# Sigmoid attention: keys on partitions for the scores, context as the stationary side of the output product

**Profile.** The page is one execution under the profiler, slowest core; times in us unless marked ns, Lnnn a source line. Parts: engine busy times, 40 slices in busy tenths (PEclk is TensorE's granted clock), DMA queues, the critical chain, the costliest instruction groups (busy, mean ns, idle before and its releaser), DMA issues. The chain is left out here.

```text
span 4190.3 us, 102801 instructions
## 1 busy us (share of the span) xinstructions
PE 3734.1 (89%) x35756; PEld 2596.3 (62%) x35756; DVE 2728.3 (65%) x5149; ACT 2271.2 (54%) x4737; POOL 1566.2 (37%) x1063
## 2 busy tenths in 40 slices
PE   6776669999999587899999999999869999999868
PEld 3554546666666365588888888888525555555546
DVE  2111528888888743688888888888266667777653
ACT  2112337777777343466666666666235666666623
POOL 0001527777777442232333332332022333333234
PEclk9888889999999798899999999999978999999979
DMA  4444133333333112522112111211322222222302
GB/s 123 138 140 129 49 94 100 94 91 99 96 89 92 61 31 53 194 68 71 59 63 70 66 65 56 70 66 37 150 56 73 69 78 73 73 73 73 103 25 57
DMA packets 224026, 342.39 MB, mean 82 GB/s; under 512 B 26207, under 2 KB 157020, under 8 KB 223102
## 3 DMA queue, kind: packets, MB, share of 16 engines
q1 hardware_dynamic: 211582, 323.73, 26.3%
q0 software_dynamic: 6720, 13.78, 1.3%
q10 hardware_dynamic: 5568, 2.75, 0.3%
HBM read 210.11 MB, written 40.83 MB: 60 GB/s over the span
## 5 line engine op out<-in xcount | busy, mean ns | idle before, releaser
L1274 ACT ACTIVATE a_pThi<-psum 125x512 f16<-125x512 f32 x672 | 380.6, 601 | 430.9 <-PE psum L1155 430.9
L1840 DVE TENSOR_REDUCE a_tops<-psum 112x2 f32<-112x1000 f32 x384 | 444.0, 1195 | 173.5 <-PE psum L1607 173.5
L1376 DVE TENSOR_REDUCE a_tops<-psum 128x1 f32<-128x500 f32 x672 | 435.9, 678 | 100.1 <-PE psum L1142 100.1
L935 DVE TENSOR_REDUCE a_ntop<-psum 125x16 bf16<-125x896 f32 x384 | 417.2, 1086 | 127.0 <-PE psum L745 120.3
L880 POOL TENSOR_TENSOR a_f<-a_p 125x896 f32<-125x896 f32 x192 | 400.6, 2086 | 212.9 <-ACT a_p L824 212.5
L1173 PE MATMUL psum<-a_vhi,a_pThi 125*128 125x128 f16 x2688 | 474.1, 219 | 0.4 <-DVE a_a L1357 0.4
L1173 PE MATMUL psum<-a_vhi,a_pTlo 125*128 125x128 f16 x2688 | 472.6, 219 | 0.0
L1173 PE MATMUL psum<-a_vlo,a_pThi 125*128 125x128 f16 x2688 | 472.2, 219 | 0.0
L1736 ACT ACTIVATE a_p<-psum 125x448 f32<-125x448 f32 x768 | 375.7, 541 | 164.1 <-PE psum L1644 159.5
L1142 PE MATMUL psum<-a_cThi,a_qx 128*128 128x500 f16 x1344 | 431.8, 376 | 18.5 <-issue 14.8
L824 ACT ACTIVATE a_p<-psum 125x448 f32<-125x448 f32 x768 | 375.5, 541 | 122.2 <-PE psum L753 117.6
(11 more groups left out here) (368 smaller groups left out, 8124.9 us busy)
## 6 DMA issues: line engine op xcount, KB each, us to landing
a_ctxT<-in_ctxT SPq DMA_DIRECT2D x96, 750.0 KB, 4.4
a_ks<-a_khi SPq DMA_DIRECT2D x512, 93.8 KB, 2.1
a_ks<-a_klo SPq DMA_DIRECT2D x384, 93.8 KB, 2.1
sa_ctxT<-in_ctxT SPq DMA_DIRECT2D x32, 750.0 KB, 15.3
sa_cx<-in_ctx SPq DMA_DIRECT2D x32, 750.0 KB
a_cx<-in_ctx SPq DMA_DIRECT2D x32, 750.0 KB
qx_scratch<-a_stage SPq DMA_DIRECT2D x4, 3584.0 KB, 10.8
a_qx<-qx_scratch SPq DMA_DIRECT2D x32, 448.0 KB, 3.4
```

Of the source, the lines that this page charges most:

```text
L935: nc.vector.tensor_reduce(ntop[s % 2][:].rearrange("p (a h) -> p a h", a=2), psum[0:KT, 2 * (s % 2):2 * (s % 2) + 2, 0:HALF].rearrange("p ...
L1274: nc.scalar.activation(pT[s % 2][0][:, 4 * i:4 * i + 4, :].rearrange("p t n -> p (t n)"), psum[0:KT, T_BANK + i, :], ACT.Copy).then_inc(hi ...
L1376: nc.vector.tensor_reduce(tops[:, s, m:m + 1], psum[:, m, 0:500], AX.X, ALU.max).then_inc(tops_done, 1)
L1840: nc.vector.tensor_reduce(tops[0:QTOP, 2 * half:2 * half + 2, i, m], psum[0:QTOP, pair_at(n):pair_at(n) + 2, 0:500], AX.X, ALU.max).then_i ...
```

**Starting point.**

| what | value |
|---|---|
| median time | 4188.56 us |
| profiled execution: time / span | 4192.19 / 4190.3 us |
| mean granted TensorE clock | 0.937 |
| TensorE busy | 3734.1 us (89%) |
| weight loads busy | 2596.3 us (62%) |
| VectorE busy | 2728.3 us (65%) |
| ScalarE busy | 2271.2 us (54%) |
| GpSimd busy | 1566.2 us (37%) |
| `ctxT` transfers of the first attention, issue to landing | 15.3 us (median of 32) |

**Reference program.**

```python
# Q = layernorm(x): (32, 56, 128); K = V = ctx: (32, 1500, 128)
Qp = jnp.einsum('bqd,ed->bqe', Q, Wq) + bq          # 64 wide
Kp = jnp.einsum('bkd,ed->bke', K, Wk) + bk
scores = jnp.einsum('bqe,bke->bqk', Qp, Kp) / math.sqrt(128)
scores = jnp.where((K_mask == 1)[:, None, :], -jnp.inf, scores)
alpha = jax.nn.sigmoid(scores)
x = x + jnp.einsum('bqk,bkv->bqv', alpha, V)
```

**Change tried.** The scores are now computed with keys on partitions: 12 products per sample with a tile of `ctxT` (125 keys) as the stationary side and `qk` (56 columns) as the moving side, six to a bank. The part of `bk` becomes a product of its own in f16: `qb` (the bias of each query in f16 in the upper 64 rows, its f16 remainder, by subtraction, in the lower ones, each spread over 64 rows) as the moving side against the constant `share` = 2/128, which starts each bank. The sigmoid writes 125 x 672 instead of 56 x 1500. The transposes, the `y` copy and the turn fall away; VectorE masks from SBUF; the output product has `cx` as the stationary and `alpha` as the moving side, so that it comes out transposed and is added to `xT` directly. The loads of SyncE are unchanged. In the third attention 27 waits that are already satisfied are put ahead of TensorE's steps.

```diff
+            pe.wait_ge(const_done, 2)
             for c in range(NCH):
                 pe.wait_ge(q_done, c + 1)
                 nc.tensor.matmul(psum[:, 4 + c, 0:CH], wk[:], qT[:, c * CH:(c + 1) * CH],
                                  start=True, stop=True).then_inc(qk_ready, 1)
-            for b in range(B):
-                last = nc.tensor.matmul(psum[0:LQ, 0, b:b + 1], qT[:, b * LQ:(b + 1) * LQ], bk[:],
-                                        start=True, stop=True)
-            last.then_inc(qb_ready, 1)
+                nc.tensor.matmul(psum[:, c, 0:CH], bk_wide[:], qT[:, c * CH:(c + 1) * CH],
+                                 start=True, stop=True).then_inc(qb_ready, 1)
...
-            def transposes(k, j):
-                for t in range(NT):
-                    last = nc.tensor.transpose(psum[0:KT, T_BANKS.start + t // 4, t % 4 * D:(t % 4 + 1) * D],
-                                               sig[i][:, t * KT:(t + 1) * KT], ident[:])
...
             def scores(k, j):
                 pe.wait_ge(ctxT_in[j], (k + 1) * 16)
                 reach(pe, picked, k, 4, 2 * (j + 1))
-                reach(pe, sig_done, k, 2, j)
-                for m in range(3):
-                    last = nc.tensor.matmul(psum[0:LQ, m, 0:500], qk[j][:], ctxT[j][:, m * 500:(m + 1) * 500],
-                                            start=True, stop=True)
+                reach(pe, sig_done, k, 2, j - 1)
+                for a in range(2):
+                    bank = psum[0:KT, 2 * j + a, 0:HALF_T * LQ].rearrange("p (t q) -> p t q", t=HALF_T)
+                    nc.tensor.matmul(bank, share[:], qbias[j][:].unsqueeze(1).broadcast_to([D, HALF_T, LQ]),
+                                     start=True, stop=False, skip_group_check=True)
+                    for n in range(HALF_T):
+                        t = HALF_T * a + n
+                        last = nc.tensor.matmul(bank[:, n, :], ctxT[j][:, t * KT:(t + 1) * KT], qk[j][:],
+                                                start=False, stop=n == HALF_T - 1, skip_group_check=True)
                 last.then_inc(s_ready, 1)
-            def turn(k, j):
-                nc.tensor.transpose(psum[:, Y_BANK, 0:D], y[j][:], ident[:]).then_inc(yT_ready, 1)
...
             def output(k, j):
                 for t in range(NT):
-                    last = nc.tensor.matmul(psum[0:LQ, O_BANK, 0:D], alpha[i][:, t, :], cx[i][:, t, :],
+                    last = nc.tensor.matmul(psum[:, O_BANK + i, 0:LQ], cx[i][:, t, :], alpha[i][:, t, :],
                                             start=t == 0, stop=t == NT - 1)
...
-                    nc.scalar.activation(
-                        sig[j][0:LQ, :].rearrange("q (a n) -> q a n", a=3), psum[0:LQ, S_BANKS, 0:500],
-                        ACT.Sigmoid, bias=bias[j][:], scale=SCALE).then_inc(sig_done, 1)
-                    if not first:
-                        leave(k, j)
+                    nc.scalar.activation(sig[j][:].rearrange("p (a t) q -> p a (t q)", a=2),
+                                         psum[0:KT, 2 * j:2 * j + 2, 0:HALF_T * LQ], ACT.Sigmoid,
+                                         scale=SCALE).then_inc(sig_done, 1)
...
+                low = qb[DK:D, c * CH:(c + 1) * CH]
+                nc.vector.tensor_tensor(low, psum[DK:D, c, 0:CH], low, ALU.subtract).then_inc(qb_done, 1)
...
# third attention
+            for _ in range(lead):          # lead = 27 in this call, 0 elsewhere
+                pe.wait_ge(qx_in[0], 16)
             over_pairs(pe, step)
```

More of the change, by code:

```diff
@@ L182, in _, with sigmoid_attention @@
                 nc.vector.tensor_scalar(dst[:], dst[:], gamma, beta, ALU.mult, ALU.add).then_inc(done, 1)
-def sigmoid_attention(ph, xT, xnT, ctxT_d, ctx_d, mask_d, wqT_d, bq_d, wk_d, bk_d, ident, psum, ahead=()):
+def sigmoid_attention(ph, xT, xnT, ctxT_d, ctx_d, mask_d, wqT_d, bq_d, wk_d, bk_d, psum, ahead=()):
     SCALE = float(D) ** -0.5
-    DK = 64
+    DK, HALF_T = 64, NT // 2
     nc = ph.nc
@@ L197, in sigmoid_attention @@
         wqT, wk, bq, bk = sb("wqT", [D, DK]), sb("wk", [DK, D]), sb("bq", [DK, 1]), sb("bk", [DK, 1])
+        bk_wide, share = sb("bk_wide", [DK, D]), sb("share", [D, KT], F16)
         masked = sb("masked", [KT, B, NT], I32)
         keep = sb("keep", [KT, B, NT])
-        qT, qkT, qb = sb("qT", [DK, T]), sb("qkT", [D, T]), sb("qb", [LQ, B])
-        qk, bias = [sb(f"qk{i}", [D, LQ]) for i in range(2)], [sb(f"bias{i}", [LQ, 1]) for i in range(2)]
+        qT, qkT, qb = sb("qT", [DK, T]), sb("qkT", [D, T]), sb("qb", [D, T], F16)
+        qk, qbias = [sb(f"qk{i}", [D, LQ]) for i in range(2)], [sb(f"qbias{i}", [D, LQ], F16) for i in range(2)]
         ctxT = [sb(f"ctxT{i}", [D, LK]) for i in range(2)]
         cx = [sb(f"cx{i}", [KT, NT, D]) for i in range(2)]
-        sig = [sb(f"sig{i}", [D, LK]) for i in range(2)]
+        sig = [sb(f"sig{i}", [KT, NT, LQ]) for i in range(2)]
         alpha = [sb(f"alpha{i}", [KT, NT, LQ]) for i in range(2)]
[L207 to L210, removed]
+        weights_in, mask_in, keep_done, const_done = sem("weights_in"), sem("mask_in"), sem("keep_done"), sem("const_done")
+        q_ready, q_done, qk_ready, qk_done, qb_ready, qb_hi, qb_done = map(
+            sem, ("q_ready", "q_done", "qk_ready", "qk_done", "qb_ready", "qb_hi", "qb_done"))
         ctxT_in = [sem(f"ctxT_in{i}") for i in range(2)]
         cx_in = [sem(f"cx_in{i}") for i in range(2)]
-        picked, s_ready, sig_done, sigT_ready, alpha_done, o_ready, y_done, yT_ready, x_done = map(
-            sem, ("picked", "s_ready", "sig_done", "sigT_ready", "alpha_done", "o_ready", "y_done", "yT_ready",
-                  "x_done"))
+        picked, s_ready, sig_done, alpha_done, o_ready, x_done = map(
+            sem, ("picked", "s_ready", "sig_done", "alpha_done", "o_ready", "x_done"))
         PEELED = 2
-        S_BANKS, T_BANKS, O_BANK, Y_BANK = slice(0, 3), slice(3, 6), 6, 7
+        O_BANK = 4
         block = ctx.enter_context(ph.block())
@@ L252, in _ @@
                                  start=True, stop=True).then_inc(qk_ready, 1)
-            for b in range(B):
-                last = nc.tensor.matmul(psum[0:LQ, 0, b:b + 1], qT[:, b * LQ:(b + 1) * LQ], bk[:],
-                                        start=True, stop=True)
-            last.then_inc(qb_ready, 1)
+                nc.tensor.matmul(psum[:, c, 0:CH], bk_wide[:], qT[:, c * CH:(c + 1) * CH],
+                                 start=True, stop=True).then_inc(qb_ready, 1)
             pe.wait_ge(qk_done, NCH)
-            pe.wait_ge(qb_done, 1)
-            def transposes(k, j):
-                i = 1 - j
-                reach(pe, sig_done, k, 2, j)
-                reach(pe, alpha_done, k, 2, j - 1)
-                for t in range(NT):
-                    last = nc.tensor.transpose(psum[0:KT, T_BANKS.start + t // 4, t % 4 * D:(t % 4 + 1) * D],
-                                               sig[i][:, t * KT:(t + 1) * KT], ident[:])
-                last.then_inc(sigT_ready, 1)
+            pe.wait_ge(qb_done, NCH)
             def scores(k, j):
@@ L272, in scores @@
                 reach(pe, picked, k, 4, 2 * (j + 1))
-                reach(pe, sig_done, k, 2, j)
-                for m in range(3):
-                    last = nc.tensor.matmul(psum[0:LQ, m, 0:500], qk[j][:], ctxT[j][:, m * 500:(m + 1) * 500],
-                                            start=True, stop=True)
+                reach(pe, sig_done, k, 2, j - 1)
[7 more added lines that the diff above has]
+                                                start=False, stop=n == HALF_T - 1, skip_group_check=True)
                 last.then_inc(s_ready, 1)
-            def turn(k, j):
-                reach(pe, y_done, k, 2, j - 1)
-                reach(pe, x_done, k, 2, j - 2)
-                nc.tensor.transpose(psum[:, Y_BANK, 0:D], y[j][:], ident[:]).then_inc(yT_ready, 1)
             def output(k, j):
@@ L289, in output @@
                 pe.wait_ge(cx_in[i], (k + j) * 16)
-                reach(pe, y_done, k, 2, j - 1)
+                reach(pe, x_done, k, 2, j - 2)
                 for t in range(NT):
-                    last = nc.tensor.matmul(psum[0:LQ, O_BANK, 0:D], alpha[i][:, t, :], cx[i][:, t, :],
+                    last = nc.tensor.matmul(psum[:, O_BANK + i, 0:LQ], cx[i][:, t, :], alpha[i][:, t, :],
                                             start=t == 0, stop=t == NT - 1)
@@ L297, in step @@
                 for j, first, _ in samples(k):
-                    if not first:
-                        transposes(k, j)
                     scores(k, j)
-                    if not (isinstance(k, int) and k == 0):
-                        turn(k, j)
                     if not first:
@@ L305, in _ @@
             over_pairs(pe, step, PEELED)
-            transposes(NPAIR, 0)
-            turn(NPAIR, 0)
             output(NPAIR, 0)
-            turn(NPAIR, 1)
         @block.scalar
@@ L316, in _ @@
```

(58 more changed lines are left out.)

**Forecast.** Transfers were taken to end most steps of the first attention: 10.6 to about 10.2 us a sample, 0.4 x 31 or 12 us gained, beginning and end about cancelling, waits costing about 1 us; predicted 4176 us, between 4152 and 4194.

**Effect.** The kernel now needs 0.58% more time.

The changed kernel takes 4215.47 us (median of 6 runs, 4206.01 to 4220.05) against 4191.30 us of the kernel before (6 runs, 4187.55 to 4196.41): a ratio of 1.0058, 95% interval 1.0047 to 1.0069. It is slower by about 24 us.

A forecast was written before the change was run, and what follows sets the result against it.

The forecast's parts named there:

- the transfers stay as they are: First attention: ctxT 2.2 us and cx 7.5 us a sample keep their rates, 9.7 us if the slow stretch goes.
- TensorE was to leave the path: First attention: without transposes, the y copy and its turn, TensorE's products take 7.5 us a sample at most, below the transfers.
- the 48 products of a sample: First attention: two-step products of scores and output, about 125 weight columns each, estimated at 7.5 us at most.
- its way to slower: First attention: TensorE gets its lower clock, products double to about 15 us a sample, ending near 4320 us; slower: chance 0.13.
- the 10.2 us to which the transfers were forecast to fall: First attention: a sample's step falls from 10.6 to about 10.2 us, gaining 0.4 x 31 or 12 us.
- The slow stretch after cx: First attention: 1.5 to 2 us at about 30 GB/s after each cx; half of its going was counted on.
- The beginning: Start of the first attention: 448-column products replace tiny ones ahead of the first scores, losing about 2 us.
- The end of the phase: End of the first attention: shorter output and no turn gain about 2 us.
- The 27 satisfied waits in the third attention: Third attention: the added waits, already satisfied, cost about 1 us.
- shifted code: Third attention: code moved by the change is a risk either way; no size given.

**Why the prediction was wrong.**

**Main cause of the measured slowdown: the address of the cx buffers.** The forecast was 12 us faster; measured were 24 us slower. Each sample loads ctxT (the transposed context, for the scores) and cx (the context rows, for the output product) through one queue. The diff allocates other small tensors ahead of the two cx buffers, and these came to lie 192 instead of 128 bytes past a multiple of 256. Their 512-byte packets, 1500 a sample, then took 31 ns instead of 27 in the median of the trace's records, and the loads of the loop ran at 134 GB/s instead of 141. Moving only these buffers in the kernel before, to the new remainder, made it slower by 22 us (4213.19 against 4191.05 us, ratio 1.0053, 1.0037 to 1.0070). Moving only them back in the changed kernel gave 4183.42 us (ratio to the kernel before 0.9985, 0.9973 to 0.9997), where the changed kernel as it is took 4198.41 us on that chip and 4215.47 us in the first comparison.

The address makes the slow executions possible and doesn't decide each one. Of all the executions on record that load cx for every sample, 25 of 50 with the new remainder took over 4206 us, and none of 76 with the old one took over 4200. But six of ten executions of the changed kernel on the second chip took 4188.89 to 4198.6 us at the new remainder. What sets one execution apart from another is not shown.

**The step that failed: "the transfers stay as they are".** The loads are the same lines in both kernels, and the prediction took their rates over. It named the transfers rightly as what ends most steps; just therefore their rate was the number to protect. What the chip does at the two remainders inside a packet is not shown by these runs; only 128 and 192 were tried. The Trainium skill, "DMA: Bandwidth & Descriptors", section "How a descriptor splits into AXI transactions", says that a transaction has to start on a 256-byte boundary, so that a descriptor that starts past one also fetches the bytes ahead of its start, and that these cost beats of 32 bytes. By that rule, as an estimate, a 512-byte packet costs 20 beats at remainder 128 and 22 at 192, a tenth more. The page says it of reading, and here the written side moved; the 27 and 31 ns agree with it in direction, and whether it is the reason no run here shows.

**TensorE was to leave the path, and didn't.** The prediction put the 48 products of a sample at 7.5 us at most, from transposes at 0.155 us each, taken where the granted clock was 0.85. With the loads of cx taken out, TensorE ran without a wait and needed 10.52 us a sample, at a granted clock of 0.50 of 2.4 GHz; about 0.6 us of it are the two f16 products for the bias, which the sum left out. The prediction had the lower clock as its way to slower, with 15 us a sample; the mechanism came, the size was 10.5. That is just above the 10.2 us to which the transfers were forecast to fall and below the 11.7 us of the changed kernel's step, so the lower clock alone costs little in the loop: with cx moved back, the first attention ended at 383 us instead of the 395.3 of the kernel before, at a clock of 0.50 and TensorE busy in 100 of 100 us. The rows show the lower level in a loop that the profile counts as busy all the time: a grant of 0.50 with 56 moving columns in both products. With the output product padded to 112 moving columns the grant was 0.75, and with 224 it was 0.83. The Trainium skill, "TensorE: Matmul & The Clock Gate", says in Part 1 that the lower level is the default and that activity releases it. By that sentence alone a loop that is busy all the time would not stay at the lower level; this one did, so the profile's busy share doesn't tell which level is granted.

**Behind the loop** the norm and router that follow took 35.6 instead of 30.5 us, at 0.64 instead of 0.77 of the clock, and the prediction had nothing for that. How much of it belongs to the change is not shown: with cx moved back, at the same clock of 0.50 in the loop, that stretch took 32.7 us at 0.71.

**The slow stretch after cx**, the last part of each load of cx at 20 to 40 GB/s, was forecast to shrink by half, if the steps meet otherwise. It does hang on how the steps meet, but not as the forecast had it. With cx moved back and TensorE setting a pace of 10.5 us, ctxT is issued in half a microsecond instead of 8 to 10 and nobody waits for what is left of the stretch. With cx moved back and TensorE quicker (the output product padded to 112 moving columns, clock 0.80), the transfers set the pace, the stretch came back and a sample took 11.1 us: 4195.00 us. So a TensorE off the path didn't bring the transfers down to the 10.2 us of the forecast there. It isn't the pace of TensorE alone either: with the same 112 columns and cx at the new remainder, an execution of 4197.21 us had hardly any slow stretch, at 146 GB/s and with TensorE idle in 24 of 100 us. In the stretch only one or two of the sixteen DMA engines are busy; why one of them falls behind stays open.

**Small terms.** The beginning was forecast to lose about 2 us; the first scores start 0.7 us later (46.5 against 45.8 us). The end of the phase was forecast to gain 2 us; that can't be told apart from the loop. The 27 satisfied waits in the third attention were put at 1 us and cost about 1.4: TensorE is idle for 16.15 instead of 14.76 us ahead of its first product there. The stage itself took 1205.4 instead of 1205.7 us, so shifted code cost nothing there.

**What to carry to other kernels.**

A diff that only adds or drops small tensors also moves every buffer allocated behind them. Where transfers set the pace, compare their rate and the length of their packets over the whole loop before and after, and if they changed under unchanged loads, look at the buffers' addresses: one unused tensor ahead of them tests it in one run. And a product turned round to fewer moving columns should be priced at the lower clock as well. The share of busy DMA engines is worth a look too: here most of the time of a sample went to a load that kept about five of sixteen engines busy.

**What was unexpected of the hardware.**

- A shift of the destination of 512-byte packets by 64 bytes was worth 22 us of 4191, in a kernel whose instructions were otherwise the same.
- TensorE can be busy in 100 of 100 us and hold a granted clock of 0.50 for the whole of a 330 us loop.
- Behind a consumer that took 10.5 us a sample the transfers kept up (144 GB/s, no waits), and behind a quicker one they did not (139 GB/s, TensorE busy in 67 of 100 us); in another execution with a quick consumer they ran at 146 GB/s.
- The load of cx, 768 KB in 512-byte packets, kept about 0.3 of the DMA engines busy at some 100 GB/s; that of ctxT, as many bytes in 6000-byte packets, 0.9 of them at some 350 GB/s.
